# Attention and quantized FFN on eight cores: residual split read in place, value weights centred later, rows and loads moved, tail split

## The chip, the cores and the metric

One Trainium2 chip, eight cores, one program on each. The metric is device microseconds of the slowest core, for one launch that does both sequences of that core. TensorE (PE), its weight loads (PEld), VectorE (DVE), ScalarE (ACT), GpSimd (POOL) and SyncE (SP, here only a queue of DMA issues) run in order each and wait for each other by semaphores.

## The reference

X is [16, 2048, 1024] in f32. First causal-masked attention with E = 1024 whose softmax runs over the queries (axis -2), so each key's row is normalized over the queries that see it, and a layer norm:

    q, k, v = X Wq + bq, X Wk + bk, X Wv + bv
    scores  = q k^T / 32, -inf where j > i;  attn = softmax(scores, axis=-2)
    x = layernorm(X + attn v)

Then three FFN blocks with 4-bit weights (q/7.5 - 1 times a scale per group of 16, plus a LoRA product of rank 32), and a last layer norm:

    h = x
    for blk in 0, 1, 2:
        y = gelu(layernorm(h W[2 blk] + b) * gamma + beta)
        h = (y W[2 blk + 1] + b) + h
    out = layernorm(x + h)

## The kernel before, in words

Each core takes two sequences of 2048 tokens. Activations lie transposed (features on partitions) in tiles of 128 features x 512 tokens. Everything lives in one SBUF tensor POOLT, whose areas are reused by stage. The program is written as five queues (class Queue); an instruction is put into its engine's queue in program order, with tokens (semaphore, count) that it waits for. So what stands ahead of an instruction in the Python text on its engine also holds it up. Eight PSUM banks go round in a list: bank_take pops the oldest free one, bank_give appends it with the token of the operation that empties it. A "group" is one accumulation of matmuls into a bank (mostly eight of 128 x 512); group_end counts groups and "units" (matmuls of 512 columns) and runs what is due: after_groups(n, f) after n groups, one of `pieces` (POOL work) every second group, or every group if more than four are left, and slots_bg, the dequantization slots, at 200 + 40 n units.

**Start.** Wk and Wq, both loaded by POOL's queue, give B = Wk^T Wq, so scores need one projection H = B x (+ u). k_x are the X chunks, k_wv the value weights (loaded on SP after chunk 1), k_bv the bias, load_lora(0, 4) the LoRA factors la_h and lb_h (POOL's queue, after X). The value weights are centred (each row's mean taken off, L340 to L348: an ACT copy with accumulation, a small DVE product, a DVE subtraction into bf16), then the bias (centre_bv), all ahead of H in the text.

**Dequantization** (dq_slot, L410): slot n does dq_scale(n) (ACT, then the POOL product L390), dq_finish(n - 1) (two LoRA matmuls on PE, a DVE sum, ACT, a POOL store to DRAM `weffs`) and dq_load(n + 1) (SP, waits until the buffer is free).

**Attention, per sequence.** h_chunk makes H by chunks of 512 tokens (evictions alternate between DVE and ACT), v_chunk makes V, c_bias a key bias. s_row(jt) computes the scores of 128 keys against all later queries, DVE's max, ACT's exps into P; z_row makes the sum's reciprocal and scales the row of V (ACT). pv_chunk(seq, ic) multiplies V by P for 512 queries, DVE adds R (x minus its mean), ACT squares it, and three groups later a matmul with ones adds the squares up (var_mm); finish makes 1/sigma (Ln, Exp) and hands four multiplications to `pieces` (POOL, L648), whose results go to DRAM (x1s). R is loaded by load_r (SP) into four half-chunk buffers RG, which are free again when their store has landed; mean_x(ic) makes the mean and registers four POOL subtractions (`subs`, L608). The order per chunk ic is: rows, remaining subs, mean_x(ic + 1), pv_chunk(ic). Rows are 0-4, 5-8, 9-12, 13-15. ffn_prefetch loads the first FFN tiles and weights, and casts two tiles by DVE 8 and 10 groups later.

**FFN.** Four tiles t of 512 tokens. y1(t, n): eight groups, ACT eviction with bias, DVE square, ones-matmul three groups later, finish with Ln and Exp (each switch between these and gelu is an ACT table load). gelus go through gel_q: step is a DVE multiplication by 1/sigma, then an ACT gelu. y2(t, n): eight groups, DVE adds h, ACT makes the bf16 copy FHB; at n = 1 POOL adds x1 into h (k_res). For n = 2, y3(t) makes token-major output: eight groups in two "pairs" (of two 128-token slices each, two banks per slice), each of eight 512-column matmuls and eight 128-column ones against a unit matrix, which add h as a sum of two bf16 terms: FHB (high, made by ACT as bf16(h + b)) and FLO (low, made by DVE as h + b - FHB). split_res puts these into res_q. After a pair come bn_stats and bn_aggr on DVE, a chain of 13 small DVE operations (reciprocal root by Newton's method), four ACT evictions with scale and bias, and two 512 KB output DMAs from POOL's queue. In sequence 0 y3(t) also loads the next sequence's tile and casts it on ACT in four parts.

`pre(rate, res_rate)`, ahead of each group, hands out work by credits, and `post()` after the group's eviction puts the rest of it:

    credit[0] = min(credit[0] + rate, 1.0)
    if gel_q and credit[0] >= 1.0: ...        # step's DVE part now, its gelu in post()
    credit[1] = min(credit[1] + res_rate, 1.0)
    if res_q and credit[1] >= 1.0: ...        # both parts in post()

Rates are (0.625, 0.6) in y1, (1.0, 0.0) in y2, (1.0, 0.6) in y3. Before y2 and y3 whatever the tile still lacks is put at once (gelus_of, and the loop over k_lo).

## Time and profile before

| what | value |
| --- | --- |
| time, median of 3 runs | 1525.66 us (1525.58 to 1608.16) |
| time of the profiled execution | 1523.56 us |
| its span, slowest core (5) | 1521.7 us (cores 1505.7 to 1521.7) |
| PE busy | 1362.3 us, 90% of the span, 6724 matmuls |
| ACT busy, DVE busy, POOL busy | 793.2, 698.7, 430.7 us |
| mean granted clock of core 5 | 0.944 |
| DMA | 192.17 MB, mean 126 GB/s |

Busy time of PE counts modelled ends of pipelined matmuls, so it is not PE at its peak. In the rows, a time in front is the start in us, the next number the duration; [x <-y] is the idle time of the engine before the instruction and what ended it. PEclk 1.00 is full clock (2.4 GHz), the other level is half of it.

### The profile page before, as it was taken

How to read it: one execution, taken by the hardware profiler on the slowest of the kernel's cores; microseconds unless marked ns; L12 is line 12 of the kernel's file. 1: busy time of each engine (PE TensorE's matmuls, PEld its weight loads, DVE VectorE, ACT ScalarE, POOL GpSimd, SP SyncE). 2: the span in 40 equal slices, each digit the busy share in tenths (PEclk: the TensorE clock that was granted, in tenths of full speed). 3: DMA queues.
4: the chain of work that ended last, by engine and by line, in shares of the span. 5: the costliest groups of instructions: out<-in, count | busy, mean ns of one | idle time of the engine just before them, and what ended most of it. 6: DMA issues, size and time to landing. Idle time of an engine off the chain costs nothing.

```text
span 1521.7 us, 21152 instructions; the slowest of 8 cores (1505.7 to 1521.7 us)
## 1 busy us (share of the span) xinstructions
PE 1362.3 (90%) x6724; PEld 625.9 (41%) x6724; DVE 698.7 (46%) x1455; ACT 793.2 (52%) x1172; POOL 430.7 (28%) x312
## 2 busy tenths in 40 slices
PE   6689999879999999999999999866999999998664
PEld 2334444434344444444444444433444444444332
DVE  1233555433344355254733734565337437545553
ACT  0233136643223366337837847656478478476542
POOL 4022356577433466620000650000000005700000
PEclk9889999989999899999999999977999999999876
DMA  9937545887755334870110550333401104600212
GB/s 142 230 118 216 172 138 139 228 231 214 253 162 178 117 126 163 267 283 1 56 56 1 173 160 1 110 140 138 166 1 56 56 1 151 182 1 1 83 56 83
DMA packets 70123, 192.17 MB, mean 126 GB/s; under 512 B 5632, under 2 KB 16128, under 8 KB 66944
## 3 DMA queue, kind: packets, MB, share of 16 engines
q1 hardware_dynamic: 47040, 131.31, 26.8%
q0 software_dynamic: 22976, 59.52, 14.2%
q8 instruction: 57, 0.93, 0.2%
q14 instruction: 50, 0.41, 0.1%
HBM read 158.03 MB, written 46.14 MB: 134 GB/s over the span
## 4 chain that ended last, share of the span: by engine, by line
PE 68%; ACT 7%; DVE 7%; DMA 7%; issue 5%; POOL 3%; SPq 1%; DVEq 0%; ACTq 0%; POOLq 0%
PE ps L212 68%; ACT POOLT L216 7%; DMA POOLT<-xt 4%; DVE POOLT L220 3%; DMA POOLT<-bv_h 2%; POOL POOLT L608 1%; DVE SM L229 1%; DVE POOLT L229 1%; DMA weffs<-POOLT 1%; POOL POOLT L102 1%; DVE SM L978 1%; POOL POOLT L648 1%; ACT L216 1%; SPq L102 1%; POOL POOLT L390 0%
## 5 line engine op out<-in xcount | busy, mean ns | idle before, releaser
L212 PE MATMUL ps<-POOLT 128*128 128x512 bf16 (+3 forms) x5600 | 1277.3, 381 | 69.2 <-ACT POOLT L216 40.3
L212 PEld LDWEIGHTS ps<-POOLT 128*128 128x128 bf16 (+1 forms) x5600 | 542.0, 99 | 732.0 <-issue 166.6
L216 ACT ACTIVATE POOLT<-ps,SM 128x512 bf16<-128x512 f32 (+3 forms) x400 | 265.3, 686 | 271.7 <-PE ps L212 157.9
L216 ACT ACTIVATE POOLT<-POOLT 128x512 bf16<-128x512 f32 (+4 forms) x298 | 217.0, 734 | 248.5 <-DVE POOLT L220 79.2
L220 DVE TENSOR_TENSOR POOLT<-POOLT 128x512 bf16<-128x512 bf16 x384 | 220.8, 596 | 243.9 <-ACT POOLT L216 227.5
L936 POOL TENSOR_TENSOR POOLT<-POOLT 128x512 f32<-128x512 f32 x64 | 93.7, 1497 | 365.3 <-DMA POOLT<-x1s 362.4
L216 ACT ACTIVATE POOLT<-POOLT,CF 128x512 bf16<-128x512 bf16 x192 | 156.2, 813 | 69.7 <-DVE POOLT L220 68.7
L390 POOL TENSOR_TENSOR POOLT<-POOLT 128x1024 f32<-128x1024 f32 x48 | 112.7, 2348 | 262.0 <-ACT POOLT L216 182.3
L220 DVE TENSOR_TENSOR POOLT<-ps,POOLT 128x512 bf16<-128x512 f32 (+1 forms) x176 | 117.3, 688 | 151.5 <-PE ps L212 144.7
L212 PE MATMUL ps<-POOLT,CB 128*128 128x512 bf16 x320 | 115.8, 392 | 21.5 <-DVE POOLT L220 12.0
L216 ACT ACTIVATE POOLT<-POOLT,SM 128x512 bf16<-128x512 f32 (+2 forms) x120 | 108.6, 920 | 46.1 <-DVE SM L223 44.4
L229 DVE SCALAR_TENSOR_TENSOR POOLT<-ps,SM,POOLT 128x512 f32<-128x512 f32 x128 | 96.0, 750 | 66.8 <-PE ps L212 66.0
L102 POOL DMA_DIRECT2D out<-POOLT x32 | 17.1, 535 | 359.7 <-ACT POOLT L216 359.7
L212 PE MATMUL ps<-CB,POOLT 128*128 128x128 bf16 x512 | 48.7, 231 | 45.5 <-ACT POOLT L216 34.0
L216 ACT ACT_TABLE_LOAD x48 | 61.6, 1283 | 41.5 <-PE ps L212 27.5
L608 POOL TENSOR_TENSOR POOLT<-POOLT 128x1024 f32<-128x1024 f32 x32 | 74.3, 2351 | 26.0 <-DMA POOLT<-xt 25.8
L648 POOL TENSOR_TENSOR POOLT<-POOLT 128x1024 f32<-128x1024 f32 x32 | 75.2, 2365 | 20.1 <-ACT POOLT L216 19.7
L229 DVE SCALAR_TENSOR_TENSOR POOLT<-POOLT,SM 128x512 bf16<-128x512 f32 x64 | 47.0, 750 | 64.6 <-ACT POOLT L216 61.8
L549 DVE TENSOR_REDUCE SM<-ps 128x1 f32<-128x512 f32 (+3 forms) x80 | 48.8, 611 | 47.2 <-PE ps L212 46.6
L212 PEld LDWEIGHTS ps<-CB,POOLT 128*128 128x128 bf16 x512 | 38.6, 104 | 69.8 <-issue 57.5
L212 PEld LDWEIGHTS ps<-POOLT,CB 128*128 128x128 bf16 x320 | 31.8, 100 | 61.8 <-issue 35.9
L978 DVE BATCH_NORM_STATS2 SM<-ps 128x6 f32<-128x512 f32 x64 | 44.0, 692 | 13.1 <-PE ps L212 13.1
(53 smaller groups left out, 295.3 us busy)
## 6 DMA issues: line engine op xcount, KB each, us to landing
POOLT<-qw_t SPq DMA_DIRECT2D x48, 512.0 KB, 4.3
POOLT<-sc_t SPq DMA_DIRECT2D x48, 512.0 KB, 5.3
POOLT<-weffs SPq DMA_DIRECT2D x24, 1024.0 KB, 7.6
...
POOLT<-x1s SPq DMA_DIRECT2D x64, 256.0 KB, 3.0
...
```

The source lines that it names most:

```text
L102: self.items.append((todo, lambda e: e.dma_start(out=out, in_=in_), slot.sem, 16))
L212: return pe.put(lambda e: e.matmul(out, lhsT, rhs, start=start, stop=stop), *after, sig=sig)
L216: return act.put(lambda e: e.activation(out, in_, func, bias=bias, scale=scale, accum_out=acc), *after)
L220: return dve.put(lambda e: e.tensor_tensor(out, a, b, op), *after)
L229: return dve.put(lambda e: e.scalar_tensor_tensor(out, a, s, b, op0, op1, accum_out=acc, reverse1=rev), *after)
L390: dq_ab[s] = pool.put(lambda e: e.tensor_tensor(q, q, f32v(a + 1024, 1024), ALU.mult), t, dq_ld[s][1])
L549: t = dve.put(lambda e, b=b, lo=lo, n=n: e.tensor_reduce(col(ro + n), ps[b][:, lo:512], AX.X, ALU.max, negate=True), p)
L608: tok = pool.put(lambda e: e.tensor_tensor(r3, r3, mb, ALU.subtract), t, k_rl[(seq, ic, h)])
L648: ta = pool.put(lambda e: e.tensor_tensor(r3, r3, rb, ALU.mult), t, *k_r)
L936: tr = pool.put(lambda e, h=h, q=q: e.tensor_tensor(h, h, FXR[q], ALU.add), kx, hb[o], th)
L978: tb.append(dve.put(lambda e, b=b, k2=k2, fo=fo: e.bn_stats(sm[:, fo + 6 * k2:fo + 6 * k2 + 6], ps[b][:]), p, *fin_free[i]))
```

## The change

1. S_FBC of the w = 3 bias gets the last bias (w = 5) added, and its negative is kept. In y2 at n = 1, h so contains the last bias, and the bf16 copy is made with the negative bias. The high term FHI is then no copy: it is the upper 16 bits of each f32 of h, read by the matmul as weights with a step of two bf16 elements. The low term is h - FHI, one DVE tensor_tensor into FHB. The ACT operation of split_res is gone.
2. Credits have the cap 1.75; rates are (0.75, 0.75) in y1 and (1.0, 1.0) in y3; a residual step is put in pre() and not in post().
3. The centring of the value weights stands after H's third chunk, that of the bias after the fourth.
4. Rows per chunk are 0-5, 6-9, 10-15, none. `subs` are kept per chunk and handed out one group (chunk 0) or three groups later; load_r(ic + 1) comes after group (1, 7) and (2, 5) and not after (1, 3) and (2, 3); X's last chunk of the next sequence is loaded after mean_x(3). ffn_prefetch thus stands directly ahead of PV chunk 3, eight groups before the FFN.
5. The last tile of the last sequence does y3 as a pair and two single slices; each of its outputs is evicted half by ACT and half by DVE and stored in halves by SP.

```diff
@@ constants
+        k_fb = v_tt(sm[:, S_FBC + 24:S_FBC + 32], sm[:, S_FBC + 24:S_FBC + 32],
+                    cf[:, C_FB + 40:C_FB + 48], ALU.add, k_fb)
+        k_fb = v_ts1(sm[:, S_T + 56:S_T + 64], cf[:, C_FB + 40:C_FB + 48], -1.0, ALU.mult, k_fb)
@@ value weights
-        for c in range(EC):
...
+        def centre_wv():
+            for c in range(EC):
...
-        k_bvc = centre_bv(k_bv)
...
                 for jc in range(4):
                     h_chunk(seq, jc, sl[jc])
+                    if jc == 2:
+                        centre_wv()
+                k_bvc = centre_bv(k_bv)
                 c_bias(seq, sl)
@@ pv_chunk
-                if et == 3 and 1 <= ic < 3:
+                if (ic, et) in ((1, 7), (2, 5)):
                     while pieces:
                         pieces.pop(0)()
                     load_r(seq, ic + 1)
                 if et == 7 and ic < 3:
-                    for _ in range(4):
-                        pieces.append(sub_piece)
+                    after_groups(1 if ic == 0 else 3, lambda: pieces.extend(
+                        [lambda: sub_piece((seq, ic + 1))] * 4))
...
-        FLO = [[b16v(F_H[t] + c * 512, 512) for c in range(EC)] for t in range(4)]
+        FHI = [[b16v(F_H[t] + c * 512, 1024).rearrange("p (k w) -> p k w", w=2)[:, :, 1]
+                for c in range(EC)] for t in range(4)]
...
-            assert not slots_bg
+            while slots_bg:
+                slots_bg.pop(0)[1]()
@@ attention loop
-                for jt in (range(0, 5), range(5, 9), range(9, 13), range(13, 16))[ic]:
+                for jt in (range(0, 6), range(6, 10), range(10, 16), ())[ic]:
...
-                    if seq == 0 and jt % 4 == 3:
+                    if seq == 0 and jt in (3, 7, 11):
                         k_x_next[jt // 4] = load_x(1, jt // 4, jt // 4, xt_read[jt // 4])
-                if ic == 3:
+                if ic == 2:
                     z_row(prev)
-                while subs:
-                    sub_piece()
+                while subs[(seq, ic)]:
+                    sub_piece((seq, ic))
                 if ic + 1 < 4:
                     mean_x(seq, ic + 1, sl[ic + 1])
+                    if seq == 0 and ic == 2:
+                        k_x_next[3] = load_x(1, 3, 3, xt_read[3])
@@ pre
-            credit[0] = min(credit[0] + rate, 1.0)
+            credit[0] = min(credit[0] + rate, 1.75)
...
-            credit[1] = min(credit[1] + res_rate, 1.0)
+            credit[1] = min(credit[1] + res_rate, 1.75)
             if res_q and credit[1] >= 1.0:
                 credit[1] -= 1.0
-                gel_now.append(res_q.pop(0))
+                res_q.pop(0)()
@@ y1
-                pre(0.625, 0.6)
+                pre(0.75, 0.75)
@@ y2
-                hb[o] = a_act(FHB[t][o], h, AF.Copy, th, *fhb_free[t])
+                if n == 1:
+                    hb[o] = a_act(FHB[t][o], h, AF.Identity, th, *fhb_free[t],
+                                  bias=col(S_T + 56 + o))
+                else:
+                    hb[o] = a_act(FHB[t][o], h, AF.Copy, th, *fhb_free[t])
@@ split_res
-                r = FHs[t][o]
-                ta = a_act(FHB[t][o], r, AF.Identity, k_res[t][o], *fhb_free[t], bias=fbc(5, o))
-                k_hi[t][o] = ta
-                k_lo[t][o] = v_stt(FLO[t][o], r, fbc(5, o), FHB[t][o], ALU.add, ALU.subtract, ta)
+                k_lo[t][o] = v_tt(FHB[t][o], FHs[t][o], FHI[t][o], ALU.subtract, k_res[t][o],
+                                  *fhb_free[t])
@@ y3
-            for pair in range(2):
+            last = g == NSEQ - 1 and t == 3
+            for pair in ([0, 1], [2], [3]) if last else ([0, 1], [2, 3]):
...
-                    pre(1.0, 0.6)
+                    pre(1.0, 1.0)
...
-                        mm(o, FHB[t][c][:, tsl], eye_b, False, False, k_hi[t][c])
-                        p = mm(o, FLO[t][c][:, tsl], eye_b, False, k == 3, k_lo[t][c], sig=k == 3)
+                        mm(o, FHI[t][c][:, tsl], eye_b, False, False, k_res[t][c])
+                        p = mm(o, FHB[t][c][:, tsl], eye_b, False, k == 3, k_lo[t][c], sig=k == 3)
...
+                        if last and h == 1:
+                            ta = v_ts(FOUT[q][:, hs], ps[b][:], col(fo + 30 + j),
+                                      col(fo + 36 + j), ALU.mult, ALU.add, t1, *fout_free[q])
+                        else:
+                            ta = a_act(FOUT[q][:, hs], ps[b][:], AF.Identity, t1, *fout_free[q],
+                                       bias=col(fo + 36 + j), scale=col(fo + 30 + j))
...
+                        if last:
+                            finals.append(sp.dma(slot(), out[:, hs], FOUT[q][:, hs], ta))
+                    if not last:
+                        k_out = pool.dma(s_out[q], out, FOUT[q], ta)
```

## Rows read from the trace of the kernel before

**Rows 1.** The page, 40 slices of 38 us: busy tenths of PE, its clock.
```profile
PE   6689999879999999999999999866999999998664
...
PEclk9889999989999899999999999977999999999876
```

**Rows 2.** Windows by stage: busy us (x count) of PE, PEld, DVE, ACT, POOL; clock; DMA.
```profile
215.00:400.00 185.00, 161.54 (x788) 73.12 (x786) 74.27 (x181) 93.32 (x161) 120.90 (x74) 0.93 0.72 206
...
780.00:820.00 40.00, 40.00 (x187) 18.16 (x186) 11.47 (x26) 23.16 (x32) 0.00 (x0) 1.00 0.15 53
924.00:964.00 40.00, 35.28 (x162) 15.54 (x161) 19.03 (x36) 31.00 (x45) 0.00 (x0) 1.00 0.00 1
964.00:1085.00 121.00, 89.41 (x540) 45.72 (x538) 69.20 (x197) 66.59 (x91) 7.49 (x14) 0.83 0.38 139
1387.00:1503.00 116.00, 83.85 (x517) 43.63 (x515) 66.08 (x182) 55.45 (x78) 7.39 (x14) 0.84 0.14 58
```

**Rows 3.** Timeline of y3, sequence 0: one eviction and the wait for it; two groups' residual matmuls.
```profile
1012.73 2.79 ACT L216 ACTIVATE POOLT<-ps,SM 128x512 f32<-128x512 f32 x4 [3.06 <-DVE SM L229]
1013.66 3.57 PE L212 MATMUL ps<-POOLT 128*128 128x512 bf16 x8 [5.98 <-ACT POOLT L216]
...
1042.08 0.61 PE L212 MATMUL ps<-CB,POOLT 128*128 128x128 bf16 x8
...
1042.53 1.89 PE L212 MATMUL ps<-POOLT 128*128 128x512 bf16 x8
...
1044.26 0.61 PE L212 MATMUL ps<-CB,POOLT 128*128 128x128 bf16 x8
```

**Rows 4.** PE's waits (us, times, longest) in 964:1085, then 215:380, then 540:660.
```profile
PE ps L212 <- ACT POOLT L216: 26.5, 8, 6.0
...
PE ps L212 <- ACT POOLT L216: 20.3, 13, 3.7
...
PE ps L212 <- ACT POOLT L216: 6.9, 6, 2.0
```

**Rows 5.** Timeline of the start; the DMA row is of 18.2:18.5 (size, us to landing).
```profile
18.25 0.80 POOL L102 DMA_DIRECT2D POOLT<-lb_h  x1
...
POOLT<-lb_h POOLq DMA_DIRECT2D x1, 256.0 KB, 63.1
...
74.71 1.06 ACT L216 ACTIVATE POOLT<-POOLT 128x1024 f32<-128x1024 f32 x1 [0.58 <-DMA POOLT<-wv_t]
...
81.45 46.28 PE L212 MATMUL ps<-POOLT 128*128 128x512 bf16 x200 [17.43 <-DVE POOLT L223]
```

**Rows 6.** Groups of instructions by form in 964:1085 (y3, sequence 0).
```profile
L220 DVE TENSOR_TENSOR POOLT<-POOLT 128x512 bf16<-128x512 bf16 x24 | 15.5, 653 | 1.3 <-ACT POOLT L216 1.3
L229 DVE SCALAR_TENSOR_TENSOR POOLT<-POOLT,SM 128x512 bf16<-128x512 f32 x21 | 15.2, 749 | 31.0 <-ACT POOLT L216 30.9
...
L216 ACT ACT_TABLE_LOAD x2 | 2.6, 1283 | 0.0
```

**Rows 7.** Timeline of the tail: first operation of DVE's chain, the evictions that wait for it.
```profile
1504.37 0.44 DVE L226 TENSOR_SCALAR SM<-SM 128x2 f32<-128x2 f32 x2
...
1507.89 2.79 ACT L216 ACTIVATE POOLT<-ps,SM 128x512 f32<-128x512 f32 x4 [5.88 <-DVE SM L229]
```

**Rows 8.** Timeline of c_bias: f32 matmuls with their weights four bytes apart.
```profile
132.07 4.55 PE L212 MATMUL ps<-CF,POOLT 1*128 1x1 f32 x32
```

**Rows 9.** Timeline of attention: a PE wait, load_r, its subtractions, a cast.
```profile
237.80 1.30 PE L212 MATMUL ps<-POOLT 128*128 128x128 bf16 x9 [2.68 <-ACT POOLT L216]
...
280.17 1.13 SPq L102 DMA_DIRECT2D POOLT<-xt  x2
...
295.80 9.25 POOL L608 TENSOR_TENSOR POOLT<-POOLT 128x1024 f32<-128x1024 f32 x4 [14.84 <-DMA POOLT<-xt]
...
647.83 2.35 DVE L715 CAST POOLT<-POOLT 128x2048 bf16<-128x2048 f32 x2
```

54 lines of the change are left out of this document (27 added, 27 removed).

## Prediction

> **What bounds the kernel now.** I read the 40 slices first: TensorE (PE) is busy nearly everywhere, but at 6 tenths in two pairs of slices near 1010 and 1450 us, where the granted clock falls too, and weak at the start and around 330 us [rows 1]. The windows by stage say how much is missing [rows 2]. An undisturbed stretch (780 to 820) has PE busy throughout at clock 1.00. The last FFN stage (y3, 32 groups of matmuls per sequence) lasts 121 us in sequence 0 (964 to 1085) and 116 us in sequence 1 (1387 to 1503), at clock 0.83 and 0.84. Where nothing disturbs it, one y3 group takes 1044.26 - 1042.08 = 2.18 us [rows 3], so 32 groups need 69.8 us. So about 50 us of the 121 are lost: 26.5 us of waits for ScalarE (ACT) [rows 4], and most of the rest is half speed (0.17 x 121 = 21 us). This is the largest loss of the kernel. Next come attention of sequence 0 (20.3 us of PE waits between 215 and 380 [rows 4], at clock 0.93 over 215 to 400 [rows 2]) and one wait of 17.43 us at 81.45 [rows 5].
>
> Why y3 waits: its engines pass work in a ring. A pair's four banks come free by four ACT evictions, which wait for VectorE's (DVE's) chain of small operations; the one at 1012.73 idled ACT for 3.06 us, and PE's next group, which needs that bank, had waited 5.98 us [rows 3]. The residual's high term is an ACT operation queued behind those evictions, its low term a DVE operation that waits for it, and the next pair's bn_stats queue behind both. Each engine waits for the other once a pair.
>
> **Residual read in place (y3).** Removed: 64 ACT operations and 64 DVE scalar_tensor_tensors of 749 ns [rows 6]; added: 64 DVE tensor_tensors. Their form (f32 minus strided bf16) is not in the trace; the nearest are the tensor_tensor at 653 ns and the old operation at 749 [rows 6]. I take 0.65; 0.75 adds 0.4 us per pair of y3. The ACT link of the ring goes: the low term waits for nothing recent, the high term for the POOL addition of the stage before. The rates also start more work early: by the credits (0.625 and 0.6 with cap 1 give one per two groups; 0.75 with cap 1.75 gives three per four) the y1 calls now issue 16 of the 32 gelus and 19 of the 32 residual steps, before 11 and 12; y3 at rate 1 then has them all out in its fourth pair of eight, and no burst of four remains ahead of a tile.
>
> New y3: a pair needs 4 x 2.18 = 8.7 us of PE. DVE needs in pairs one to three 4 x (0.65 gelu multiply + 0.65 residual + 0.65 bn_stats at its pitch) = 7.8, plus 0.2 of aggregation and the chain, 1507.89 - 1504.37 = 3.5 [rows 7]: 11.5 us. So DVE falls behind by 2.8 us in each of pairs two and three. The banks forgive 8.7 - 0.7 - 0.2 - 3.5 - 0.7 = 3.6 us of it, so PE waits 2.0 us; the fourth pair has no residual steps, and the last four have only bn_stats and chain (6.5 us). y3 = 69.8 + 0.4 (two statistics matmuls) + 2 + 0.8 spare = 73 us, at the fast clock. Gain 48 + 43 = 91 us. If DVE's 11.5 ruled all eight pairs, y3 would be 92 and the gain 53.
>
> The high term's weights are now read with a step of two elements, 256 loads in all. No row has such a load. Below: the present pitch, 8 residual matmuls in 0.45 us (1042.08 to 1042.53 [rows 3]), so 56 ns each, no change. Above: the only rows whose weights lie four bytes apart, 32 f32 passes in 4.55 us [rows 8], 142 ns each, +86 x 256 = 22 us. I take the low end, because it is the row of the same instruction with the same type and shape. By that the 256 would cost up to 56 ns more, 14 us; no row shows it.
>
> **y1 of the last block.** PE waits 4.7 us in four waits in 924 to 964, the same in the second sequence: ACT, 31.0 of 40 us busy [rows 2], comes late with the evictions around its table loads, since the high terms (one per two groups) are interleaved. Now ACT has 8 x 0.6 (evictions) + 6 x 0.72 (gelus, 0.82 less the overlap) + 2 x 1.28 (table loads [rows 6]) + 1.3 = 13 us per 15.5 us call: waits gone, -9 in all. The other y1 calls get two more gelus each, the same 13 us: I count nothing, at most +4.
>
> **Value weights later (start).** DVE and ACT stand in the centring until bv lands, the last ACT step at 74.71 plus bv; meanwhile H's evictions queue behind it, so PE stops at 64.0 with all banks full until 81.45 [rows 5]. The 17.4 us do not all come back, for what is late next is the LoRA factor: lb_h was issued at 18.25 and landed 63.1 us later, at 81.4 [rows 5]. H's second chunk runs from 64.0; after six groups (74.4) dq_finish(0) puts a matmul on PE that needs lb: PE waits 7 us, until 81.5. From there 18 groups of H remain instead of 24, 6 x 1.73 = -10.4. But the centring now sits behind the third H chunk as one block of 8 x 1.16 = 9.3 us on ACT (row of 74.71, with its accumulator read), behind a dequantization slot (unit 320 falls on that chunk's last group) of 3.2 us, then 1 us on DVE; the fourth chunk's first eviction comes 14 us into it, while the free banks cover 9.5: +5, and +2 for the clock after it. Net -3. Bounds: -19 (neither new wait) to +3.
>
> **Rows ahead and loads later (attention).** Each P and V that a PV chunk needs is now ready one row earlier; of the 20.3 us of waits in sequence 0 some 15 are of this kind (2.68 at 237.80 is one [rows 9]), and half of the 13 us of slow clock goes with them. Against it: load_r(0, 2), issued at 280.17 now, comes behind one more dq_load (unit 1000), 6 us later; its subtractions, 9.25 us of POOL that begin at 295.80 after a wait of 14.84 [rows 9], start at about 300 with PV chunk 2 started at 295, where PE waits 1.5 to 3. In return the normalization of chunk 1 no longer queues behind them. But POOL becomes dense: 12 + 12 pieces of 2.33 (56), 10 dequantization products (23.5) and the DMA issues (12) are 91 us in about 100. I take -15; bounds 0 and -30. Sequence 1: of 6.9 us of waits [rows 4] nearly all are of that kind, with 3 us of clock; against it cast_h(0), 2.35 us [rows 9], comes due only at PV's last group, so that PE waits some 2.5 for it, and load_r(1, 2) is late by 2.5: -5. Casts hidden before are thus no longer hidden. Bounds +3 and -10.
>
> **Tail.** After PE's end: bn_stats, chain, four evictions of 2.79 us [rows 7], DMA issue. Halves on ACT and DVE take 0.7 instead of 2.8, but the last chain starts 1.1 us later behind the chain of pair 2: -1.5. The two constants at the start and the biased Identity in y2 lie in idle time of DVE and ACT: nothing.
>
> **Sum.** 1523.6 (the profiled execution; its span is 1521.7) - 91 - 9 - 3 - 15 - 5 - 1.5 = 1399. The median of the runs is 2.1 us higher: 1401, which I round to 1400.
>
> **Rivals.**
> - DVE becomes the bound of y3 in every pair (11.5 against 8.7, if the new operation is slower than 0.65 and the lag isn't recovered). For it: its chain is latency, not work. Against: no gelus after the fourth pair. 1400 + 38 = 1438.
> - Strided weight loads at 142 ns: 1422. For: only f32 rows show such spacing. Against: those passes are of another type.
> - POOL bounds attention, so its 20 us don't come: 1420. For: the 91 us in 100; against: half of POOL's idle now is waiting for one load.
> - The ring was not ACT's: gelus and evictions keep ACT and DVE in step, and y3 gains only the removed bursts (some 15 us of waits): 1400 + 76 = 1476. Against: without the high terms DVE has nothing recent of ACT's to wait for, and 5.98 us before one bank [rows 3] is more than gelus explain.
> - Slower than before: a strided weight load so slow that it bounds y3. It would have to cost 126 / 256 = 0.49 us more than now; at 0.6 us more, 1400 + 154 = 1554. Against: even the f32 pass is 0.14.
>
> **How the numbers follow.** Forecast 0.58, DVE bound 0.12, strided loads 0.10, POOL 0.13, ring kept 0.04, slower 0.03. Forecast's own spread, from the bounds of start and attention, is 1378 to 1418; up to 1442 the next three are held. Range 1376 to 1442. A measurement of this kernel tells about 2%, 30 us, from no change: faster 0.95 (all but part of the last two), within 2% 0.03, slower 0.02.
>
> **What would show it.** y3 at 73 us with clock near 1.00, ACT idle in it, no PE wait of over 2 us; residual pitch 56 ns (strided loads right) or above. A PE wait for lb_h near 74 and one for DVE near 112. Attention of sequence 0 shorter by 15 us, with normalizations ahead of subtractions on POOL. A wait of 2.5 us at the first y1 group. Wrong if y3 stays above 85 us, or if DVE's operation takes over 0.8 us.

## The result, and the profile after

The changed kernel takes 1443.4 us (median) against 1525.6 before: a ratio of 0.946, 95% interval 0.944 to 0.948. That is faster, as forecast, but 43 us above the forecast of 1400 and just outside the range (1442). In some executions, of any kernel here, the cores of a die ran at a lower granted clock and the time was longer; times and ratios below are those of the others. The slowest core of the profiled execution is core 5 in both kernels, with a span of 1521.7 us before and 1441.7 after, so the two can be compared stretch by stretch, each from its first TensorE instruction to that of the next (the end is counted from PE's last matmul):

| stretch | before | after | change | forecast |
|---|---|---|---|---|
| start, to the key sums of sequence 0 | 127.7 | 122.2 | -5.5 | -3 |
| value chunks and attention 0, H and V of sequence 1 | 366.7 | 368.2 | +1.5 | -15 |
| key sums and attention 1, to the first y1 matmul | 162.8 | 171.2 | +8.3 | -5 |
| y1 and y2 of sequence 0 | 307.0 | 306.9 | 0 | -4.5 |
| y3 of sequence 0 | 115.7 | 73.2 | -42.6 | -48 |
| y1 and y2 of sequence 1 | 307.6 | 306.0 | -1.6 | -4.5 |
| y3 of sequence 1 | 115.7 | 74.6 | -41.1 | -43 |
| end | 18.6 | 19.6 | +1.0 | -1.5 |
| sum | 1521.7 | 1441.7 | -80.0 | -124.5 |

y3 carries the gain. The 45 us that are missing lie mostly in attention: 30 us in its two stretches, though the changed order should have helped there.

The page of the kernel after, its 40 slices (PE's busy tenths and its clock; compare [rows 1]). The weak slices at y3 are gone; slice 9 (288 to 324 us) is now the weakest behind the start:

```profile
PE   6979999969899999888999999999989999999994
...
PEclk9988999989999999989999999999999999999998
```

Windows by stage of the kernel after (compare [rows 2]):

```profile
215.00:400.00 185.00, 161.76 (x786) 73.81 (x784) 77.16 (x182) 91.49 (x159) 120.45 (x73) 0.92 0.72 212
...
924.00:964.00 40.00, 39.40 (x182) 17.61 (x180) 24.08 (x47) 33.71 (x45) 0.00 (x0) 1.00 0.00 1
968.00:1042.00 74.00, 71.14 (x519) 39.94 (x518) 56.95 (x171) 46.44 (x61) 7.49 (x14) 1.00 0.58 204
```

The attention stretch is as it was, PE busy 161.8 of 185 us, against 161.5. In y3 PE is busy 71.1 of 74 us with its clock at 1.00, where it had been 0.83. The end of y1 has lost its waits (39.4 of 40 us busy, before 35.3).

One pair of y3 after, timeline of PE and ACT (compare [rows 3]), and DVE's groups by form over all y3 of sequence 0 (compare [rows 6]):

```profile
1005.09 2.79 ACT L216 ACTIVATE POOLT<-ps,SM 128x512 f32<-128x512 f32 x4 [3.30 <-DVE SM L229]
...
1006.01 1.89 PE L212 MATMUL ps<-POOLT 128*128 128x512 bf16 x8 [2.23 <-ACT POOLT L216]
1007.74 0.61 PE L212 MATMUL ps<-CB,POOLT 128*128 128x128 bf16 x8
1008.18 1.89 PE L212 MATMUL ps<-POOLT 128*128 128x512 bf16 x8
1009.91 0.61 PE L212 MATMUL ps<-CB,POOLT 128*128 128x128 bf16 x8
```

```profile
L220 DVE TENSOR_TENSOR POOLT<-POOLT 128x512 bf16<-128x512 bf16 x18 | 11.5, 642 | 0.1
...
L220 DVE TENSOR_TENSOR POOLT<-POOLT 128x512 bf16<-128x512 f32 x15 | 10.3, 686 | 0.0
```

The wait of 5.98 us before a bank is now 2.23. Eight residual matmuls, half of them with their weights two elements apart, take 1008.18 - 1007.74 = 0.44 us, as before (0.45): the strided weights cost nothing here. By my estimate from the Trainium skill (TensorE: Matmul & The Clock Gate, section on weight-path perf modes), which says that the fast load reads 32 bits at a time, all 256 of them could have cost up to 14 us; the trace shows nothing of that cost. It doesn't show how long a load takes by itself: one that still ends within a matmul's 56 ns could have grown unseen. DVE's low terms no longer wait for anything: idle time before them is 0.0 us, where it was 31.0, nearly all for ACT.

The start and attention after, timelines of PE, ACT and POOL (compare [rows 5] and [rows 9]):

```profile
80.37 1.06 ACT L216 ACTIVATE POOLT<-POOLT 128x1024 f32<-128x1024 int32 x1 [15.12 <-DMA POOLT<-qw_t]
...
83.51 33.12 PE L212 MATMUL ps<-POOLT 32*128 32x512 bf16 x136 [8.68 <-DMA POOLT<-lb_h]
118.65 3.61 PE L212 MATMUL ps<-POOLT 128*128 128x512 bf16 x16 [2.02 <-DVE POOLT L223]
```

```profile
242.39 0.38 PE L212 MATMUL ps<-POOLT,CB 128*128 128x512 bf16 x1 [2.89 <-ACT POOLT L216]
...
292.53 4.66 POOL L652 TENSOR_TENSOR POOLT<-POOLT 128x1024 f32<-128x1024 f32 x2 [0.70 <-ACT POOLT L216]
...
299.47 4.67 POOL L652 TENSOR_TENSOR POOLT<-POOLT 128x1024 f32<-128x1024 f32 x2
...
308.19 9.23 POOL L612 TENSOR_TENSOR POOLT<-POOLT 128x1024 f32<-128x1024 f32 x4
...
317.51 0.60 ACT L216 ACTIVATE POOLT<-ps 128x512 f32<-128x512 f32 x1 [12.15 <-POOL POOLT L612]
...
318.88 0.58 PE L212 MATMUL ps<-POOLT,CB 128*128 128x512 bf16 x1 [12.74 <-ACT POOLT L216]
```

Read the second fence from below. PE stands for 12.74 us before a statistics matmul, which needs a square of ACT's. ACT stands for 12.15 us before the eviction of the mean of chunk 3 (`mean_x`, now ahead of PV chunk 2). That eviction overwrites the only mean buffer, so it needs the last of chunk 2's four subtractions on POOL (L612 here), and the squares queue behind it on ACT. The subtractions start at 308.19, behind four normalizations (L652), where before they started at 295.80 [rows 9]. The 13 small waits of [rows 4] (215 to 380 us) have become three: 2.89, 3.55 and 12.74 us, together 19.2 us where it was 20.3. Sequence 1 has the same picture (8.88 us at 618.28).

The end after, timelines of PE, DVE and ACT (compare [rows 7]):

```profile
1421.52 0.61 PE L212 MATMUL ps<-CB,POOLT 128*128 128x128 bf16 x8
...
1425.94 1.29 DVE L994 BATCH_NORM_STATS2 SM<-ps 128x6 f32<-128x512 f32 x2
...
1431.12 0.78 ACT L216 ACTIVATE POOLT<-ps,SM 128x512 f32<-128x512 f32 x1 [5.15 <-DVE SM L229]
```

PE ends at 1422.1, but DVE reaches the last two bn_stats only at 1425.94, as the chain and the halves of the slice before stand in front. The last eviction begins 9.0 us after PE's end; before the change the last ones began 4.7 us after it.

### The profile page after: what moved, and what is told of

The parts are those of the page before. It is cut to its first block, busy times and chain, and to the rows that moved or that the text cites. A ratio compares the mean times of both kernels' runs of the same rounds, so it can differ in the third digit from the quotient of the medians.

```text
span 1441.7 us, 21149 instructions; the slowest of 8 cores (1429.3 to 1441.7 us)
## 1 busy us (share of the span) xinstructions
PE 1339.1 (93%) x6724; PEld 620.1 (43%) x6724; DVE 698.4 (48%) x1474; ACT 750.5 (52%) x1104; POOL 424.5 (29%) x308
## 3 DMA queue, kind: packets, MB, share of 16 engines
q0 software_dynamic: 22400, 57.42, 14.3%
## 4 chain that ended last, share of the span: by engine, by line
PE 79%; DVE 5%; POOL 5%; issue 4%; ACT 3%; DMA 2%; another core or an unknown queue 1%; DVEq 0%; SPq 0%; ACTq 0%; POOLq 0%
PE ps L212 79%; ACT POOLT L216 3%; DVE POOLT L220 2%; POOL POOLT L612 2%; POOL POOLT L652 2%; DMA POOLT<-wq 1%; POOL POOLT L102 1%; DVE SM L994 1%; DMA POOLT<-bv_h 1%; DVE SM L229 1%; DVE POOLT L226 0%; POOL POOLT L394 0%; DVEq L108 0%; DVE POOLT L721 0%
## 5 line engine op out<-in xcount | busy, mean ns | idle before, releaser
L212 PE MATMUL ps<-POOLT 128*128 128x512 bf16 (+2 forms) x5600 | 1262.0, 378 | 30.7 <-DMA POOLT<-lb_h 8.7
L216 ACT ACTIVATE POOLT<-ps,SM 128x512 bf16<-128x512 f32 (+4 forms) x396 | 262.6, 683 | 258.7 <-PE ps L212 156.5
L220 DVE TENSOR_TENSOR POOLT<-POOLT 128x512 bf16<-128x512 bf16 (+1 forms) x448 | 254.4, 604 | 211.9 <-ACT POOLT L216 191.6
L216 ACT ACTIVATE POOLT<-POOLT 128x512 bf16<-128x512 f32 (+4 forms) x234 | 175.8, 762 | 228.0 <-DMA POOLT<-qw_t 83.6
L952 POOL TENSOR_TENSOR POOLT<-POOLT 128x512 f32<-128x512 f32 x64 | 89.6, 1424 | 373.8 <-DMA POOLT<-x1s 366.2
L216 ACT ACTIVATE POOLT<-POOLT,CF 128x512 bf16<-128x512 bf16 x192 | 154.3, 808 | 26.4 <-DVE POOLT L220 25.6
L229 DVE SCALAR_TENSOR_TENSOR POOLT<-ps,SM,POOLT 128x512 f32<-128x512 f32 x128 | 96.2, 752 | 82.5 <-PE ps L212 81.7
L652 POOL TENSOR_TENSOR POOLT<-POOLT 128x1024 f32<-128x1024 f32 x32 | 75.4, 2372 | 41.1 <-ACT POOLT L216 34.8
L612 POOL TENSOR_TENSOR POOLT<-POOLT 128x1024 f32<-128x1024 f32 x32 | 74.3, 2353 | 1.4 <-ACT POOLT L216 0.9
L223 DVE TENSOR_SCALAR POOLT<-ps,SM 128x512 bf16<-128x512 f32 (+1 forms) x36 | 27.0, 756 | 58.4 <-PE ps L212 57.7
L994 DVE BATCH_NORM_STATS2 SM<-ps 128x6 f32<-128x512 f32 x64 | 43.4, 692 | 10.5 <-PE ps L212 9.2
L229 DVE SCALAR_TENSOR_TENSOR POOLT<-POOLT,ps 128x512 f32<-128x512 f32 x48 | 30.9, 682 | 28.3 <-POOL POOLT L394 15.7
L216 ACT ACTIVATE POOLT<-ps 128x512 bf16<-128x512 f32 (+2 forms) x24 | 13.6, 595 | 57.7 <-PE ps L212 35.7
```

Source lines behind the costliest of these rows:

```text
L212: return pe.put(lambda e: e.matmul(out, lhsT, rhs, start=start, stop=stop), *after, sig=sig)
L216: return act.put(lambda e: e.activation(out, in_, func, bias=bias, scale=scale, accum_out=acc), *after)
L220: return dve.put(lambda e: e.tensor_tensor(out, a, b, op), *after)
L223: return dve.put(lambda e: e.tensor_scalar(out, a, s1, s2, op0, op1), *after)
L229: return dve.put(lambda e: e.scalar_tensor_tensor(out, a, s, b, op0, op1, accum_out=acc, reverse1=rev), *after)
L612: tok = pool.put(lambda e: e.tensor_tensor(r3, r3, mb, ALU.subtract), t, k_rl[(seq, ic, h)])
```

## The experiments

Most of these edits move a few us, while the cores of one run differ by more: the stretch with attention of sequence 0 takes 356 to 368 us on the eight cores of the changed kernel. So I take marks on each core of the profiled execution (DVE's operation on the key sums in each sequence, the first square of y1, the first and last row of bn_stats in the timeline of each y3, the span's end), and compare medians of the eight cores. These marks lie a few us behind those of the first table. Where the tail is split, the last row holds two bn_stats and counts by its start, 0.6 us ahead of the last one: y3 (1) and the end are to be taken together there. The kernel before took 1522 to 1528 us on the chips that were used, so totals a few us apart are compared by their ratios to it. In us:

| kernel | key sums 0 | attention 0 | attention 1 | y1, y2 (0) | y3 (0) | y1, y2 (1) | y3 (1) | end |
|---|---|---|---|---|---|---|---|---|
| before | 137.3 | 360.2 | 154.3 | 307.6 | 112.3 | 310.8 | 112.2 | 18.5 |
| changed | 131.6 | 363.4 | 167.1 | 305.7 | 70.8 | 308.2 | 75.9 | 15.8 |
| rates_before | 131.6 | 364.9 | 166.1 | 304.5 | 79.9 | 308.6 | 85.0 | 15.8 |
| before_rates | 136.3 | 363.9 | 151.1 | 312.1 | 85.9 | 315.3 | 85.0 | 18.6 |
| y1_rates | 131.0 | 365.9 | 167.0 | 304.8 | 70.8 | 309.3 | 75.9 | 15.8 |
| att_before | 130.9 | 362.8 | 151.2 | 305.8 | 70.9 | 308.7 | 75.8 | 15.8 |
| subs_first | 130.9 | 367.8 | 154.7 | 304.2 | 71.7 | 308.3 | 74.7 | 15.8 |
| both_early | 131.1 | 359.6 | 155.3 | 304.2 | 71.7 | 309.1 | 75.1 | 15.8 |
| two_means | 130.9 | 360.4 | 160.2 | 305.5 | 70.8 | 308.2 | 75.9 | 15.8 |
| start_loads | 122.8 | 361.6 | 167.4 | 305.6 | 70.8 | 308.1 | 75.9 | 15.8 |
| tail_before | 133.2 | 365.3 | 166.1 | 305.6 | 70.8 | 308.2 | 72.1 | 18.5 |
| tail_pairs | 133.6 | 367.1 | 166.0 | 305.7 | 70.8 | 308.2 | 72.1 | 16.8 |
| all_one_mean | 122.8 | 359.7 | 155.9 | 304.2 | 71.7 | 309.8 | 72.0 | 16.8 |
| all_two_means | 124.2 | 360.7 | 154.6 | 304.5 | 71.7 | 308.0 | 71.9 | 16.8 |
| stats_later | 122.9 | 349.2 | 146.2 | 305.1 | 70.8 | 308.4 | 72.0 | 16.8 |
| no_product | 122.4 | 359.6 | 150.4 | 304.6 | 71.3 | 308.2 | 72.2 | 16.8 |
| stats_cast | 121.0 | 348.9 | 144.8 | 304.3 | 71.7 | 309.4 | 72.0 | 16.8 |
| stats_rows_back | 122.8 | 357.5 | 148.1 | 304.6 | 71.8 | 309.4 | 72.0 | 16.8 |
| stats_alone | 131.3 | 358.1 | 147.8 | 305.1 | 70.8 | 308.4 | 75.5 | 15.8 |
| before_stats | 137.2 | 363.1 | 149.0 | 306.5 | 112.4 | 311.1 | 112.1 | 18.4 |

"Attention 0" holds the value chunks and H and V of sequence 1 too. Its median lies between 361.6 and 367.1 in the changed kernel and five others that have nothing changed there, so a difference of up to 5 us between two kernels can be noise. In attention 1 the same six lie between 166.0 and 167.4.

### Attention: the order of the change

**att_before**, the changed kernel with attention ordered as before:

```diff
-                if (ic, et) in ((1, 7), (2, 5)):
+                if (ic, et) in ((1, 3), (2, 3)):
...
-                    after_groups(1 if ic == 0 else 3, lambda: pieces.extend(
-                        [lambda: sub_piece((seq, ic + 1))] * 4))
+                    pieces.extend([lambda: sub_piece((seq, ic + 1))] * 4)
...
-                for jt in (range(0, 6), range(6, 10), range(10, 16), ())[ic]:
+                for jt in (range(0, 5), range(5, 9), range(9, 13), range(13, 16))[ic]:
```

(with `z_row` of the last row at chunk 3 and `load_x` of row 15's chunk in the loop again)

> The changed kernel with attention ordered as before (rows 0-4, 5-8, 9-12, 13-15, subtractions put out at once after group 7, load_r at group 3 of PV chunks 1 and 2), all else changed. In the changed kernel attention with the value chunks took 368.2 us in sequence 0 and 169.1 in sequence 1 (rows and PV), against 366.7 and 162.8 before. Theory 1, the new order of attention is itself a loss: both stretches come back to 366.7 and 162.8, total 1443.4 - 8 = 1435. Theory 2, the new order brings the 15 us that I forecast and something outside it (the later start of dequantization, the new slots) takes them: total 1443.4 + 12 = 1455 or more.

Measured: 1432.8 us, ratio 0.941 (0.939 to 0.943). Attention 0 stays at 362.8, attention 1 falls from 167.1 to 151.2. Theory 1 holds: the new order was a loss, as far as it can be seen all in sequence 1, and twice the 8.3 us of the first table there.

**subs_first**, only the second of those three edits:

> The changed kernel, but the four subtractions of the next chunk go to GpSimd at once after group 7 and no longer 1 or 3 groups later, behind the normalizations. Theory 1, the stall of 12.74 us at 318.9 (and 8.88 at 618.3) is the mean's eviction on ScalarE, which waits for the last subtraction (done 317.4) with the squares queued behind it: the subtractions can then start when the load has landed (301.5), end at 310.8, and the stall falls by some 6 us to 6 or less; sequence 1 by 6 as well: total 1443.4 - 8 to -12 = 1433. Theory 2, GpSimd has too much work whichever comes first: the normalizations become late instead, the stalls move, total within 3 us of 1443.

Measured: 1434.9 us, ratio 0.942 (0.940 to 0.944). Timelines of POOL, ACT and PE on its slowest core:

```profile
298.23 9.25 POOL L612 TENSOR_TENSOR POOLT<-POOLT 128x1024 f32<-128x1024 f32 x4 [8.02 <-DMA POOLT<-xt]
...
307.57 0.60 ACT L216 ACTIVATE POOLT<-ps 128x512 f32<-128x512 f32 x1 [5.96 <-POOL POOLT L612]
...
308.94 0.59 PE L212 MATMUL ps<-POOLT,CB 128*128 128x512 bf16 x1 [8.63 <-ACT POOLT L216]
...
344.45 0.59 PE L212 MATMUL ps<-POOLT,CB 128*128 128x512 bf16 x1 [7.75 <-ACT POOLT L216]
```

The subtractions start 10 us earlier and now wait for their load; PE's stall shrinks with them (12.74 to 8.63; in sequence 1 the longest wait falls from 8.9 to 3.8). That one line is worth 12 us in attention 1 (167.1 to 154.7). Attention 0 gets nothing: a new stall of 7.75 us has come one chunk later, at 344.45. So theory 1 is right in one sequence of two.

**both_early**, the first two edits; the rows stay ahead:

> As subs_first, and load_r(seq, 2) is issued after group 3 of PV chunk 1, load_r(seq, 3) after group 3 of chunk 2, as before; the rows stay one ahead. Theory 1 (what costs is only how late the subtractions end): they run at about 296 to 305, no stall of over 4 us is left in attention, sequence 0 takes 368.2 - 15 = 353, sequence 1 some 160: total about 1420. Theory 2 (GpSimd too dense): total 1435 or more, the stalls are elsewhere. If it equals subs_first, the late load was hidden.

Measured: 1428.1 us, ratio 0.938 (0.936 to 0.940). That is 7 us less than subs_first, so the later load was not hidden. With att_before this is the comparison of the rows alone: ahead 359.6 and 155.3, as before 362.8 and 151.2. The sums are 514.9 and 514.0, so the rows ahead are worth nothing here, and what the new order cost (530.5 in the changed kernel) is the late subtractions and loads. Theory 1's 353 did not come; nor is it theory 2, since the total is under 1435.

**two_means**, a second buffer for the mean, which takes the place of one of the six square buffers (the changed kernel otherwise):

```diff
-            t = a_act(mu, ps[b][:], AF.Copy, p, *mu_free)
+            mfree = (mu_free, mu2_free)[ic % 2]
+            t = a_act(MU[ic % 2], ps[b][:], AF.Copy, p, k_v[15], *mfree)
```

> The changed kernel with two buffers for the mean instead of one (odd chunks use the second; one square buffer fewer), so that the mean's eviction of chunk 3 waits for nothing of chunk 2. Theory 1: ScalarE's waits of 12.15 (at 317.5) and 9.75 us (at 617.0) in front of that eviction are gone; what is left is VectorE's addition, which needs only its own subtraction (the first done at 310.5): the PE stalls fall from 12.74 and 8.88 to some 6 and 3, total 1443.4 - 12 = 1431. Theory 2, the eviction was only the last of several that were late (subtractions late as such): the stalls stay within 2 us and VectorE is named as what they wait for, total 1441 to 1443.

Measured: 1439.6 us, ratio 0.946 with a wide interval (0.943 to 0.950), by which it can't be told from the changed kernel. The stalls fall to 7.5 and 4.1 us (PE's longest waits for ACT in each attention, on core 0), attention 1 to 160.2. So the eviction made the stall longer, and the rest stays without it; that the rest is the late subtractions as such, subs_first and both_early speak for. Half of theory 1.

### y3: the residual or the rates

**rates_before**, the changed kernel with the old rates, and **before_rates**, the kernel before with the new ones. The edit of the second (the first is its reverse):

```diff
-            credit[0] = min(credit[0] + rate, 1.0)
+            credit[0] = min(credit[0] + rate, 1.75)
...
-                gel_now.append(res_q.pop(0))
+                res_q.pop(0)()
...
-                pre(0.625, 0.6)
+                pre(0.75, 0.75)
...
-                    pre(1.0, 0.6)
+                    pre(1.0, 1.0)
```

> The changed kernel with the rates of before: credits capped at 1.0, 0.625 and 0.6 per group in y1, 1.0 and 0.6 in y3, residual steps taken behind the group; the residual is still read in place. From the first to the last bn_stats of sequence 0, y3 took 112.4 us before and 70.8 after. Theory 1 (my forecast: the ring through ScalarE's high term was the loss, the rates only spread what is left): 112.4 falls to 85 or less, total under 1475. Theory 2 (the rates did it: the burst of steps ahead of each tile and the late gelus were the loss): y3 stays above 100, total 1495 or more.

> The kernel before with only the changed rates (cap 1.75, 0.75 and 0.75 in y1, 1.0 and 1.0 in y3, residual steps taken ahead of the group); high and low terms as before, the high one still on ScalarE. Theory 1 (the ring): each low term still waits for ScalarE, y3 stays at 100 us or more against 112.4, total 1505 to 1530. Theory 2 (the rates): y3 falls to 85 or less, total under 1475.

Measured: 1461.9 us, ratio 0.964 with a wide interval (0.954 to 0.974), and 1478.4 us, ratio 0.970 (0.967 to 0.973). y3 of sequence 0 takes 112.3 us before, 79.9 with the residual in place alone, 85.9 with the rates alone, 70.8 with both. The first two gains are 32.4 and 26.4 us; together they are not 58.8 but 41.5. For the first kernel theory 1 is right. For the second theory 2 is nearly right (it said 85 or less and a total under 1475): 85.9 is far below the 100 that I had said for a ring still closed. So either edit by itself gives most of the gain. Groups of DVE by form for the two, core 5, over y3 of sequence 0:

```profile
L229 DVE SCALAR_TENSOR_TENSOR POOLT<-POOLT,SM 128x512 bf16<-128x512 f32 x13 | 9.7, 748 | 12.2 <-ACT POOLT L216 12.2
```

```profile
L220 DVE TENSOR_TENSOR POOLT<-POOLT 128x512 bf16<-128x512 f32 x20 | 13.1, 679 | 0.0
```

With the rates alone (first line) there are 13 steps left for y3, before 21, and DVE waits 12.2 us for ACT's high terms instead of 31.0: the ring is closed still, but has fewer turns. Which part of that edit does it (the cap, the rates, or the step's place ahead of the group) was not run apart. With the residual alone 20 steps are left and none waits. Outside y3 the rates cost where the high terms are on ACT: y1 and y2 take 312.1 and 315.3, against 307.6 and 310.8. From y1's first square to the last bn_stats (the sum of the four columns) that makes -44.6 us for the rates, -64.9 for the residual and -82.3 for both.

**y1_rates**, `pre(0.75 if n == 2 else 0.625, 0.75)` in y1:

> The changed kernel, with the gelus' rate in the y1 calls of the first two blocks back at 0.625 per group. The stretch from the first y1 to the first bn_stats of y3 took 307.6 us before and 305.7 after, and I forecast 303. Theory 1 (the faster gelus in these calls put ScalarE late, seen as new waits of 0.4 to 1.8 us): 303 to 304 in both sequences, total -4. Theory 2: the waits come from something else (the cap of 1.75, which lets two gelus run back to back): within 0.5 us of the changed kernel.

Measured: 304.8 and 309.3 against 305.7 and 308.2, nothing in sum; its total, 1444.6 us from two executions, can't show so little. Nearest to theory 2: the new small waits in y1 are not from this rate. That they come from the cap was not run.

### Start and end

**start_loads**, LoRA's loads ahead of two X chunks, the first dequantization loads ahead of the value weights:

```diff
-        k_x = [load_x(0, ic, ic) for ic in range(4)]
-        k_wv = [sp.dma(slot(), f32v(A_V + o * 1024, 1024), wv_t[o * 128:(o + 1) * 128, :],
-                       k_x[1]) for o in range(EC)]
+        k_x = [load_x(0, ic, ic) for ic in range(2)]
...
+        load_lora(0, 4)
+        k_x += [load_x(0, ic, ic) for ic in (2, 3)]
...
         dq_load(1)
+        k_wv = [sp.dma(slot(), f32v(A_V + o * 1024, 1024), wv_t[o * 128:(o + 1) * 128, :],
+                       k_x[1]) for o in range(EC)]
```

> The changed kernel, with both LoRA loads issued on GpSimd's queue ahead of the third and fourth chunk of X, and the first two dequantization loads issued on SyncE's queue ahead of the value weights. Theory 1 (what is late at 83.5 is first lb_h, a wait of 8.68 us on PE, and qw_t behind it, 15.12 us on ScalarE, because both queue behind 8 MB of other loads): both waits go, and the end of the key sums (131.8 on core 5, 131.3 the median of cores) falls by 6 to 10 us to about 124, total 1434 to 1437. Theory 2 (all start loads share one bandwidth, so that whatever comes first makes X or the value weights late): a wait on X at H's third chunk or a longer one in the centring takes it back, within 2 us of 131.3.

Measured: 1436.2 us, ratio 0.943 (0.940 to 0.946), which by itself can't be told from the changed kernel's 0.946; but the key sums come at 122.8 instead of 131.6. Theory 1. Timeline of PE from its second chunk of H on; between 57.73 and 105 us it waits for nothing:

```profile
57.73 47.62 PE L212 MATMUL ps<-POOLT 128*128 128x512 bf16 x216
107.91 5.30 PE L212 MATMUL ps<-POOLT 128*128 128x512 bf16 x16 [2.56 <-DVE POOLT L223]
```

**tail_before** (`last = False`) and **tail_pairs** (the last two slices as one pair, its evictions and stores in halves):

```diff
-            last = g == NSEQ - 1 and t == 3
-            for pair in ([0, 1], [2], [3]) if last else ([0, 1], [2, 3]):
+            for pair in ([0, 1], [2, 3]):
+                last = g == NSEQ - 1 and t == 3 and pair[0] == 2
```

> The changed kernel with the end as before: slices 2 and 3 of the last tile as one pair, all evictions on ScalarE, whole rows stored by GpSimd. From y3's first to its last bn_stats, sequence 1 takes 75.9 us in the changed kernel and sequence 0 takes 70.8; from the last bn_stats to the span's end it is 15.8 after, 18.5 before. Theory 1 (three chains of 3.5 us and the halves stand on VectorE ahead of the last bn_stats, which comes 5 us late): 70.9 + 18.5 = 89.4 against 91.7, so about 2 us less than the changed kernel. Theory 2 (my forecast, the split gives 1.5): 1.5 us more than the changed kernel.

> The changed kernel with slices 2 and 3 in one pair again (one chain), but that last pair's evictions still in halves on ScalarE and VectorE and stored in halves by SyncE; the pair before it goes by ScalarE alone. Theory 1 (the extra chain is the cost, the halves the gain): last bn_stats at 70.9, then 15.8 + 0.8 for the second half: 87.5 against 91.7, 4 us less than the changed kernel and 2 less than tail_before. Theory 2 (the halves on VectorE cost as much as the chain): no better than tail_before.

Measured: last y3 and end together 90.6 and 88.9 us against 91.7. Both signs are those of theory 1, with half and two thirds of its sizes. The totals, 1443.9 (0.946) and 1445.7 us (0.947), can't show 1 and 3 us.

### Together, and what held attention

**all_one_mean** is both_early, start_loads and tail_pairs in one; **all_two_means** adds the second mean buffer.

> The changed kernel with what helped so far: both_early (subtractions at once, loads after group 3), start_loads and tail_pairs. By the single runs, each against the kernel before on its own chip: changed kernel 0.946, both_early 0.938, start_loads 8.5 us at the key sums, tail_pairs 4. Theory 1, the gains add: 1443.4 - 12 - 8.5 - 4 = 1419, a ratio of 0.930. Theory 2, attention of sequence 0 takes them back (it took between 355 and 368 us on the cores of every run so far, whatever its order): 1428 to 1435.

> As all_one_mean, with two buffers for the mean. Theory 1 (the mean's eviction is still ScalarE's last wait in the stalls of 5.0 and 4.1 us that both_early left at 304.6 and 342.8): these fall to 2 or less, total 4 to 6 us below all_one_mean. Theory 2 (with the subtractions early, the square of the first group is late anyway, since the addition waits for PV's bank and ScalarE for its exps): within 2 us of all_one_mean.

Measured: 1421.7 us, ratio 0.931 (0.929 to 0.932), and 1421.1, 0.930 (0.929 to 0.932). The gains add up, theory 1 for the first; theory 2 for the second. Attention 0 is at 359.7, no better than before the change.

What stands there is in ACT's timeline, with PE's wait below it (all_one_mean):

```profile
227.90 0.69 ACT L216 ACTIVATE POOLT<-ps,SM 128x512 bf16<-128x512 f32 x1
...
228.56 1.15 ACT L216 ACTIVATE POOLT<-POOLT,SM 128x1024 bf16<-128x1024 bf16 x1
229.60 0.60 ACT L216 ACTIVATE POOLT<-ps 128x512 f32<-128x512 f32 x1
230.08 1.67 ACT L216 ACTIVATE POOLT<-POOLT 128x512 bf16<-128x512 f32 x3
```

```profile
226.28 1.79 PE L212 MATMUL ps<-POOLT 128*128 128x512 bf16 x12
230.97 0.38 PE L212 MATMUL ps<-POOLT,CB 128*128 128x512 bf16 x1 [2.89 <-ACT POOLT L216]
```

PE does three groups of PV chunk 0 (12 matmuls, 1.79 us) and then wants the first square. ACT is still at the last row's exps, its V row (1.15 us) and the mean (0.60); only then come the squares at 230.08. With the rows ahead the exps no longer hold up a PV matmul. They hold up the statistics, three groups later.

**stats_later** is all_one_mean with that distance changed. **no_product** is all_one_mean without GpSimd's products of the dequantization: the weights go on without their scales, so it computes something else and only its times are of use. **stats_cast** is stats_later with the casts two groups earlier:

```diff
-                after_groups(3, lambda c=et, q=q, ta=ta: var_mm(c, q, ta))
+                after_groups(5, lambda c=et, q=q, ta=ta: var_mm(c, q, ta))
```

```diff
-            dq_ab[s] = pool.put(lambda e: e.tensor_tensor(q, q, f32v(a + 1024, 1024), ALU.mult),
-                                t, dq_ld[s][1])
+            dq_ab[s] = t
```

```diff
-            after_groups(8, lambda: cast_h(0))
-            after_groups(10, lambda: late_cast())
+            after_groups(6, lambda: cast_h(0))
+            after_groups(8, lambda: late_cast())
```

> As all_one_mean, but a PV group's statistics matmul is issued 5 groups behind it and no longer 3. Open is why the rows ahead gave nothing in sequence 0: there the small waits for exps in PV are gone, but the first statistics matmuls of chunks 0 and 1 now wait 2.89 and 3.55 us for squares that stand on ScalarE behind the last row's exps. Theory 1 (ScalarE's order: what the rows ahead freed came back as this wait): both waits fall below 1 us, the waits of chunks 2 and 3 (5.0 and 4.1) by some 2 us each; attention of sequence 0 takes 352 to 355 as the median of cores against 359.7, total 1417 to 1419. Theory 2 (ScalarE or GpSimd has too much work in chunks 0 to 3, whatever the order): the waits move once more, 358 to 361.

> As all_one_mean, with GpSimd's 48 products of the dequantization left out (the weights go on without their scales). Theory A (GpSimd is the bound of attention of sequence 0, as my rival had it: 91 us of work in 100): 23 us of its work in that stretch go, subtractions and normalizations come earlier, the waits fall from some 16 to under 8 us and attention of sequence 0 takes under 352 as the median of cores. Theory B (it is ScalarE's order): the waits of chunks 0 and 1 (2.89 and 3.55) stay, those of chunks 2 and 3 fall by 2 at most; 356 to 361.

> As stats_later, and cast_h(0) and late_cast come two groups earlier (6 and 8 behind the prefetch). PE waits 1.86 us for the cast at the first y1 group in the changed kernel. Theory 1: this wait goes and nothing else moves, 2 us less than stats_later from the key sums of sequence 1 to the first square of y1 (155.9 to 154). Theory 2: the two casts (4.7 us of VectorE) now stand in front of PV's additions, and the load of h may not have landed: the wait moves into PV, no gain.

Measured: stats_later 1402.5 us, ratio 0.921 (0.918 to 0.923). Attention 0 takes 349.2 and attention 1 146.2, 10.5 and 9.7 us less for one number. Theory 1, and more than it said. PE's waits for ACT between 120 and 480 us, in all_one_mean and then in stats_later, core 6 of both:

```profile
PE ps L212 <- ACT POOLT L216: 15.0, 4, 4.3
```

```profile
PE ps L212 <- ACT POOLT L216: 4.6, 4, 1.7
```

Core 6 shows the largest fall. Over the eight cores these waits make 14.5 to 17.3 us in all_one_mean and 4.6 to 14.3 in stats_later, so they are reduced and not gone. What is left hangs on a load; timelines of POOL and PE on the slowest core of stats_later:

```profile
324.77 4.65 POOL L609 TENSOR_TENSOR POOLT<-POOLT 128x1024 f32<-128x1024 f32 x2 [11.61 <-DMA POOLT<-xt]
```

```profile
328.93 0.59 PE L212 MATMUL ps<-POOLT,CB 128*128 128x512 bf16 x1 [7.39 <-ACT POOLT L216]
```

The subtractions, no longer late by their order, stand 11.61 us for R from DRAM, and PE's longest wait follows. That an earlier load would take it away was not run.

no_product: 1410.3 us, ratio 0.926 (0.924 to 0.928); attention 0 takes 359.6 as with the products, attention 1 150.4. Theory B for sequence 0: with 35 us less work (82.5 instead of 117.7 us busy in 210 to 395, on the slowest core of each) GpSimd changes nothing in the median there. In sequence 1 it gave 5.5 us, which I hadn't said.

stats_cast: 1400.5 us, ratio 0.919 (0.917 to 0.921), the lowest of all, but not to be told from stats_later by its total. On core 4 the wait for the cast falls from 1.9 to 0.8 us; attention 1 goes from 146.2 to 144.8, which is no more than its noise. The sign is theory 1's, the size less than it said.

The last three separate the rows from the distance:

> As stats_later, with the rows, row 3's load and z_row placed as before (0-4, 5-8, 9-12, 13-15). stats_later takes 349.2 us in attention of sequence 0 and 146.2 in sequence 1 (medians of the cores), all_one_mean 359.7 and 155.9. Theory 1 (rows ahead are worth what I forecast, once the statistics matmuls no longer catch it): 349.2 + 10 to 15 = 359 to 364, and 146.2 + 5 = 151, total 1417 or more. Theory 2 (the distance of the statistics alone is the gain, the rows ahead are worth little in either setting): 349 to 352 and 145 to 148, total 1400 to 1406.

> The changed kernel with nothing but the statistics matmuls 5 groups behind instead of 3. Theory 1 (what the distance gives does not need the early subtractions): the stalls at 242 and 278 go, those of 12.74 and 8.88 fall by 4 (two PV groups of 2.2 us): 363.4 - 10 = 353 and 167.1 - 9 = 158, total 1424. Theory 2 (with the subtractions late, ScalarE still stands at the mean's eviction, and only the two small waits go): 358 and 165, total 1436.

> The kernel before with nothing but the statistics matmuls 5 groups behind. Theory 1 (the distance is what holds attention in the old order too): 360.2 - 8 = 352 and 154.3 - 7 = 147, total 1510. Theory 2 (the old order's waits are those for exps in PV, 13 of them in sequence 0, which the distance does not touch): 357 to 360 and 152 to 154, total 1520 to 1525.

Measured: stats_rows_back 1413.6 us, ratio 0.927 (0.925 to 0.929); stats_alone 1418.3, 0.931 (0.929 to 0.933); before_stats 1515.7, 0.994 (0.993 to 0.996). Attention 0 and 1 in sum, subtractions and loads of R early in all four cells. (all_one_mean and both_early stand for one case; att_before and both_early have the start and the tail of the changed kernel, the others the new ones, and these moved attention by no more than its noise.)

| | statistics 3 groups behind | 5 groups behind |
|---|---|---|
| rows as before | 514.0 (att_before) | 505.6 (stats_rows_back) |
| rows ahead | 514.9, 515.6 (both_early, all_one_mean) | 495.4 (stats_later) |

The rows ahead are worth 0 at a distance of 3 and 10 us at 5: 8.3 in sequence 0 (357.5 to 349.2) and 1.9 in sequence 1. That lies between the two theories, nearer to the first in sequence 0 and to the second in sequence 1. With the rows back, PE's waits of 2.68, 1.72, 1.50 and 1.44 us inside PV chunks, which the kernel before has, are back too. The distance is worth 8 us with the old rows (5.3 of them in attention 0, near its noise) and 20 with the rows ahead. stats_alone is the changed kernel with nothing but the 5: attention 1 falls from 167.1 to 147.8, so there the distance also covers the late subtractions; theory 1, with 10 us more than it said. Attention 0 takes 358.1, as theory 2 said, with waits of up to 10.43 us left on its slowest core. In the kernel before, attention 1 gains 5.3 us, near theory 1, and attention 0 nothing, as theory 2 had it. The total falls by 9 us, more than the medians of the cores show, and its ratio is too close to 1 to be called faster; this run leaves open what the distance is worth in the old kernel.

## Why the prediction was wrong

- **Start, -3: right mechanism, -5.5 measured.** The wait for lb_h came where I had put it (8.68 up to 83.5, said 7), and the one after the centring was 2.02, said 5. No run has this part of the change alone.
- **Rows ahead, -15 and -5: the step that failed.** Attention gave +1.5 and +8.3, 30 us off the forecast. Two sentences were wrong. "some 15 are of this kind [...], and half of the 13 us of slow clock goes with them" took a wait that goes for time that is gained, and didn't ask what ScalarE has next in its queue. The exps moved ahead of the squares, and the statistics matmuls, three groups behind, caught the same lateness; at five groups the rows ahead do give 8.3 us in sequence 0. And "In return the normalization of chunk 1 no longer queues behind them" read as a benefit what was the loss: the normalizations now stood before the subtractions, the mean's eviction waits for the subtractions and the squares for it, 12.74 and 8.88 us. I had 1.5 to 3 us for that place, and in sequence 1 only 2.5 us for the later load. In the medians the late subtractions and loads cost 16 us (530.5 against 514.9), and the rows ahead, on which my 15 and 5 us rested, gave nothing against that.
- **Cast at the first y1 group, +2.5: right,** 1.86 us (PE's wait at 661.53), and half of it goes if the cast is issued earlier.
- **y3, -91: -83.7.** The new length was right: 73 forecast, 73.2 and 74.6 measured, in the first pairs bound by DVE (its chains start at 978.92, 990.23 and 1001.55, a period of 11.3 us against 11.5), with a wait of 2.23 us against 2.0 and the clock at 1.00. So the rival by which DVE bounds every pair (1438) is refuted; that the measured total lies near its number is chance. The 121 us of before were misread. The window of [rows 2] ran to 1085, while y3 ended at 1079.86, where the next y1 begins (PE's timeline of the kernel before):

```profile
1079.41 0.61 PE L212 MATMUL ps<-CB,POOLT 128*128 128x128 bf16 x8
1079.86 5.34 PE L212 MATMUL ps<-POOLT 128*128 128x512 bf16 x24
```

  5.2 us of y1 were counted as y3. And the cause was only half as I told it: my rival "ring kept" expected 15 us from the removed bursts alone, but the rates alone give 44.6 us of the FFN's 82.3, with the ring still there. With the rates alone 8 steps fewer are left for y3 (13, before 21) and its waits for ACT fall from 31.0 to 12.2 us: a step taken in y1 is a turn of the ring less in y3.
- **Strided weights, 0 taken of a possible 22: right,** 0.44 us for eight matmuls.
- **y1 of the last block, -9: -1.6 in all.** Its waits went (39.4 of 40 us busy), but y1's other calls have new ones of up to 1.8 us (PE's timeline after, in the first block):

```profile
681.98 0.38 PE L212 MATMUL ps<-POOLT,CB 128*128 128x512 bf16 x1 [1.77 <-DVE POOLT L220]
```

  "I count nothing, at most +4" was the term; what it was is +7 over both sequences. The rates explain little of it (without them 304.5 and 308.6, with them 305.7 and 308.2); its cause stays open.
- **Tail, -1.5: +1.0, a step that failed too.** I let the last chain start 1.1 us later than before. It starts 4.3 us later: 5.5 us behind PE's end (1427.64 against 1422.13), where it was 1.2 before and is 1.2 in tail_pairs, since the halves and the chain of the slice before stand ahead of the last bn_stats.
- **POOL bounds attention, the rival at 1420:** by the amount of its work, no, as far as no_product shows it: in its order of work attention 0 does not change with 35 us less. By the order of its work, yes: PE's longest stall of the changed kernel ends with POOL's subtractions. What less work would give in that order was not run.
